# Softmax rows of a windowed attention normalised on GpSimd, and four orders of work moved

### What does this kernel compute?

```python
h = table[tokens] + bias
xn = layernorm(layernorm(h), g, b)
q, k, v = split(xn @ qkv_w)                      # 8 heads x 64
sim = q @ k^T / 8 over windows of 64, one to each side, |i - j| <= 64
light = softmax(sim) @ v @ out_w
# router, for queries and for keys
for 20 steps: a = e * (logk - logsumexp((s + b) / e)); b = -relu(s + a)
scores = exp((s + a + b) / e); idx = top_k(scores, 256)
heavy = attention among the 256 routed rows (rope, one null key)
h = h + light + scatter(heavy, idx, null_q elsewhere)
c = f*c + i*g over the 4 batch entries (forget gate, input gate, tanh)
h = h + tanh(x @ wo^T + c @ uo^T + bo)           # x = layernorm(h)
```

### Which lines change?

GpSimd multiplies the probabilities with the reciprocals of their row sums, before they are transposed; the spreading of the reciprocals is gone, and ScalarE evicts the output by a plain copy. GpSimd's gathers and embedding additions are dealt out between these multiplications, one piece a half tile. In the descent the logarithm with its two table loads stands behind ScalarE's copy of the next input, and VectorE's update at the start of the next tile. SyncE issues a tile's values behind the next stage load and ahead of the row stores. The lists are written in one tile and read back in the next. In the routed attention the state products move from step 26 to the last step.

```diff
+        def gather_piece(pool, b, k):
+
+            r, s = divmod(k % (2 * (KSEL // P)), KSEL // P)
+            at = r * (KSEL // P) + s
+            if k < 2 * (KSEL // P):
+                pool.indirect_dma_start(h_rows[b][:, at, :], None, norm_rows,
+                                        bass.IndirectOffsetOnAxis(ap=sel_idx[:, r * B + b, s:s + 1], axis=0)
+                                        ).then_inc(got_rows[b], 16)
+            else:
+                pool.indirect_dma_start(h_rope[b][:, at, :], None, ap["rope"],
+                                        bass.IndirectOffsetOnAxis(ap=ridx[:, r * B + b, s:s + 1], axis=0)
+                                        ).then_inc(got_rope[b], 16)
...
-            def pe_rbc(pe):
-
-                for c in range(HC):
-                    i = nc.tensor.transpose(ps_b[:, c * P:(c + 1) * P], rwide[:, c, :], ident[:])
-                i.then_inc(rbc_done, 1)
...
-                    pe.wait_ge(exp_done, 2 * g)
+                    pe.wait_ge(norm_done, 2 * g)
                     pe.wait_ge(ptA_ev, 2 * g - 1)
                     pe.wait_ge(ptB_ev, 2 * g - 1)
                     pe_pT(pe, 1)
-
-                    pe.wait_ge(rden_done, g)
-                    pe.wait_ge(v_ev, upto(g + 2))
-                    pe_rbc(pe)
...
-                pe.wait_ge(exp_done, 2 * g + 1)
+                pe.wait_ge(norm_done, 2 * g + 1)
                 pe_pT(pe, 0)
...
                 for h in range(4):
-                    l, e = divmod(h, 2)
-                    at = 4 * e + 2 * u + l
                     i = nc.scalar.activation(prob[:, u, :, h, :], prob[:, u, :, h, :], ACT.Exp, bias=nmx[:, u, h:h + 1], scale=SCALE,
-                                             accum_out=den[:, at:at + 1])
+                                             accum_out=den[:, u, h:h + 1])
...
-            def act_rbc(act, n):
-                act.wait_ge(rbc_done, n)
-                nc.scalar.copy(rbc[:].rearrange("p c j -> p (c j)"), ps_b[:]).then_inc(rbc_ev, 1)
+            def act_oT(act, n):
+                act.wait_ge(pv_done, n)
...
+                nc.scalar.copy(oT[:].rearrange("p (e u) j -> p e (u j)", e=2), ps_cd[:, :, D:2 * D]).then_inc(oT_ev, 1)
...
                     act_ptB(act, 2 * g, 1)
-                    act_rbc(act, g)
                 act_exp(act, 2 * g + 1, 0)
                 if qkv:
                     act_q(act, g + 3, (k + 2) % 4)
+                if past(g):
+                    act_oT(act, g)
...
                 if xt:
                     act_xT(act, g + 4)
+                if extra and extra.act_last:
+                    extra.act_last(act)
...
-            def dve_rden(dve, n):
-
-                dve.wait_ge(exp_done, 2 * n)
-                nc.vector.reciprocal(rden[:], den[:]).then_inc(rden_in, 1)
-                dve.wait_ge(rden_in, n)
-                nc.vector.tensor_copy(rwide[:].rearrange("p c (e d) -> p (c e) d", e=2),
-                                      rden[:].rearrange("p (h o) -> p h o", o=1).broadcast_to([P, H, DH])).then_inc(rden_done, 1)
+            def dve_rden(dve, n, u):
+
+                dve.wait_ge(exp_done, n)
+                nc.vector.reciprocal(rden[:, u, :], den[:, u, :]).then_inc(rden_done, 1)
+
+            def pool_norm(pool, n, u):
+
+                pool.wait_ge(rden_done, n)
+                rows = prob[:, u, :, :, :]
+                nc.gpsimd.tensor_tensor(rows, rows, rden[:, u, :].rearrange("p (o h q) -> p o h q", o=1, q=1)
+                                        .broadcast_to([P, 3, 4, DH]), ALU.mult).then_inc(norm_done, 1)
...
-            def dve_oT(dve, n):
-                dve.wait_ge(pv_done, n)
-                dve.wait_ge(rbc_ev, n)
-                nc.vector.tensor_tensor(oT[:].rearrange("p (e u) j -> p e (u j)", e=2), ps_cd[:, :, D:2 * D],
-                                        rbc[:].rearrange("p (e u) j -> p e (u j)", e=2), ALU.mult).then_inc(oT_ev, 1)
...
-                if past(g):
-                    dve_oT(dve, g)
+                dve_rden(dve, 2 * g + 1, 0)
                 dve_max(dve, 2 * g + 2, 1, mask)
                 if extra and extra.dve_2:
                     extra.dve_2(dve)
-                dve_rden(dve, g + 1)
+                dve_rden(dve, 2 * g + 2, 1)
...
+            def descend_update(dve, i):
+
+                base = i * DS
+                dve.wait_ge(ln_done, i + 1)
+                dve.wait_ge(v, base + 1)
...
+                nc.vector.tensor_copy(carry[:, 15:16], mk[:, 0:1]).then_inc(diff_ready, 1)
...
-                e.act_early, e.dve_2, e.act_mid, e.dve_5 = exps, sums, logs, update
+                e.act_early, e.dve_2, e.act_last = exps, sums, logs
+                if i:
+                    e.dve_1 = lambda dve: descend_update(dve, i - 1)
...
-                if g == T_LISTS + 1:
+                if g == T_LISTS + 2:
...
                     sp_v(sp, 1)
+                    sp_v(sp, 2)
                     for g in range(NT):
-                        if g + 2 <= NT:
-                            sp_v(sp, g + 2)
                         if g < NT - 3:
                             if (g + 3) % EB == 0 or g == 0:
                                 sp.wait_ge(xn_saved, 16 * ((g + 3) // EB + 1))
                             sp_stage(sp, g + 3, g + 3)
                         if g == 0:
                             sp_xn(sp, 1)
+                        if g + 3 <= NT:
+                            sp_v(sp, g + 3)
...
-                            sp_lists(sp)
+                            sp_lists_out(sp)
+                        if g == T_LISTS + 1:
+                            sp_lists_back(sp)
...
+                    for n in range(FIRST, FIRST + 2):
+                        pool_gather(pool, n + 1, (n + 1) % 2)
+                        pool_add(pool, n, n % 2, 0, EB)
+
+                    def embed(half):
+
+                        n, piece = FIRST + 2 + half // 3, half % 3
+                        if n >= NB:
+                            return
                         if n + 1 < NB:
-                            pool_gather(pool, n + 1, (n + 1) % 2)
-                        pool_add(pool, n, n % 2)
-                    pool.wait_ge(part_max, 1)
-                    nc.gpsimd.partition_all_reduce(smax[:], smax1[:], P, bass.bass_isa.ReduceOp.max).then_inc(all_max, 1)
-
-                    pool.wait_ge(idx_ready, 1)
-                    pool.wait_ge(hn_saved, NB * 16)
-                    pool.wait_ge(xn_saved, NB * 16)
-                    for b in range(B):
-                        gather_routed(pool, b, h_rows[b], h_rope[b])
+                            if piece == 0:
+                                pool_ids(pool, n + 1, (n + 1) % 2)
+                            for k in ((0, 1), (2,), (3,))[piece]:
+                                pool_fetch(pool, (n + 1) % 2, k)
+                        pool_add(pool, n, n % 2, (0, 0, 2)[piece], (0, 2, 4)[piece])
+
+                    def fetch_routed(half):
+
+                        for at in range(3 * half, min(3 * half + 3, 8 * B)):
+                            gather_piece(pool, at // 8, at % 8)
+                    for g in range(NT):
+                        for u in range(2):
+                            pool_norm(pool, 2 * g + u + 1, u)
+                            embed(2 * g + u)
+                            if g == T_MAX and u == 1:
+                                pool.wait_ge(part_max, 1)
+                                nc.gpsimd.partition_all_reduce(smax[:], smax1[:], P, bass.bass_isa.ReduceOp.max).then_inc(all_max, 1)
+                            if g == T_LISTS + 3 and u == 0:
+                                pool.wait_ge(idx_ready, 1)
+                                pool.wait_ge(hn_saved, NB * 16)
+                                pool.wait_ge(xn_saved, NB * 16)
+                            if g >= T_LISTS + 3:
+                                fetch_routed(2 * (g - T_LISTS - 3) + u)
+                    for half in range(2 * (NT - T_LISTS - 3), 11):
+                        fetch_routed(half)
...
-                if step == 26:
-                    names.append(("state", 0))
                 if step >= 7 and (step - 7) % HC == 0:
                     names.append(("out", (step - 7) // HC))
+                if step == LAST - 1:
+                    names.append(("state", 0))
```

More of the change, by code:

```diff
@@ L189, in light @@
             probT = st("probT", [P, 2, 6, P])
-            den = st("den", [P, H])
-            rden = st("rden", [P, H])
+            den = st("den", [P, 2, 4])
+            rden = st("rden", [P, 2, 4])
             vn = st("vn", [P, 2, 2, HC * DH])
-            rwide = st("rwide", [P, HC, P])
-            rbc = st("rbc", [P, HC, P])
             oT = st("oT", [P, HC, P])
@@ L214, in light @@
             pv_done, oT_ev, rden_done = sem("l_pv_done"), sem("l_oT_ev"), sem("l_rden_done")
-            rbc_done, rbc_ev = sem("l_rbc_done"), sem("l_rbc_ev")
-            rden_in = sem("l_rden_in")
+            norm_done = sem("l_norm_done")
```

(57 more changed lines are left out.)

### What did one profiled run look like?

How to read it: one execution, slowest core, us unless ns; L and a number is a source line. 1 busy time by engine, 2 the same in 40 slices (tenths; PEclk the granted TensorE clock), 3 DMA queues, 4 the chain that set the end, 5 groups by cost and what they waited for, 6 DMA issues and landing times. The chain is left out here.

```text
span 1451.6 us, 36858 instructions
## 1 busy us (share of the span) xinstructions
PE 1356.2 (93%) x14470; PEld 1004.1 (69%) x14470; DVE 869.6 (60%) x3341; ACT 737.6 (51%) x2091; POOL 275.0 (19%) x308
## 2 busy tenths in 40 slices
PE   5788999999999999999989997999799999999996
PEld 4677888888888888888878884555444645546444
DVE  5778788876566665676765455565445435545322
ACT  2666677776777777645443554445321312313212
POOL 6787000000000000000000340234350330511102
PEclk9899999999999999999999999999899999999998
DMA  7444232323111111111101221001140120420101
GB/s 203 139 141 130 58 93 93 93 93 93 29 29 35 35 35 30 28 35 35 33 25 25 68 67 62 2 15 27 28 78 0 60 56 0 93 23 14 44 0 58
DMA packets 74819, 80.13 MB, mean 55 GB/s; under 512 B 16672, under 2 KB 68256, under 8 KB 74528
## 3 DMA queue, kind: packets, MB, share of 16 engines
q1 hardware_dynamic: 67232, 58.47, 13.7%
q0 software_dynamic: 7424, 19.41, 6.4%
HBM read 34.84 MB, written 26.23 MB: 42 GB/s over the span
## 5 line engine op out<-in xcount | busy, mean ns | idle before, releaser
L453 ACT ACTIVATE prob<-prob,nmx 128x192 f32<-128x192 f32 x512 | 226.4, 444 | 145.2 <-DVE nmx L496 145.1
L288 PE MATMUL ps_a<-xT,wqkv 128*128 128x128 f32 x2048 | 268.4, 286 | 23.4 <-ACT xT L431 20.1
L288 PEld LDWEIGHTS ps_a<-xT,wqkv 128*128 128x128 f32 x2048 | 247.0, 197 | 35.6 <-ACT xT L431 26.3
L1820 ACT ACTIVATE fgates<-fps_g,fbias 128x512 f32<-128x512 f32 x96 | 62.2, 686 | 243.1 <-PE fps_g L1764 125.3
L1753 PE MATMUL fps_g<-fxT,fw 128*128 128x512 f32 x384 | 170.8, 602 | 8.4 <-DVE fxT L1846 4.9
L492 DVE CUSTOM_DVE_ANT_0 prob<-ps_sim,masks 128x192 f32<-128x192 f32 x512 | 151.8, 353 | 5.8 <-issue 5.7
L1753 PEld LDWEIGHTS fps_g<-fxT,fw 128*128 128x128 f32 x384 | 73.3, 193 | 100.4 <-issue 95.5
L1764 PE MATMUL fps_g<-fcT,fw 128*128 128x512 f32 x288 | 125.6, 593 | 0.0
L356 PE MATMUL ps_cd<-wo,oT 128*128 128x256 f32 x512 | 121.2, 380 | 0.8 <-DVE oT L520 0.8
L297 PE MATMUL ps_b<-wqkv,xT 128*128 128x512 f32 x256 | 120.8, 594 | 0.0
L325 PE MATMUL ps_pT<-ident,prob 128*128 128x128 f32 x768 | 109.9, 279 | 4.5 <-DVE probT L500 3.8
(11 more groups left out here) (248 smaller groups left out, 2379.8 us busy)
## 6 DMA issues: line engine op xcount, KB each, us to landing
vw<-vn SPq DMA_DIRECT2D x256, 64.0 KB
norm_rows<-h_wqo SPq DMA_DIRECT2D x16, 512.0 KB
light_rows<-h_rows SPq DMA_DIRECT2D x16, 512.0 KB, 3.2
out<-fy SPq DMA_DIRECT2D x32, 256.0 KB, 2.1
stage<-light_rows SPq DMA_DIRECT2D x61, 128.0 KB, 2.6
fw<-in_ffn_w SPq DMA_DIRECT2D x1, 2048.0 KB, 7.4
wqkv<-in_wqkv SPq DMA_DIRECT2D x3, 512.0 KB, 4.7
h_wkv<-in_table,idc POOLq DMA_INDIRECT x64, 3.9
```

Source lines behind the costliest of these rows:

```text
L288: i = nc.tensor.matmul(ps[:, m * P:(m + 1) * P], wqkv[:, c, col + m * P:col + (m + 1) * P], xT[:, c, :], start=(c == 0), stop=(c == DC - 1))
L453: i = nc.scalar.activation(prob[:, u, :, h, :], prob[:, u, :, h, :], ACT.Exp, bias=nmx[:, u, h:h + 1], scale=SCALE, accum_out=den[:, at:at ...
L1820: nc.scalar.activation(gates[:, q, :], ps_g[:, m * 3 + q, :], ACT.Tanh if q == 2 else ACT.Sigmoid, bias=(bias if b else bias0)[:, q, m:m + ...
```

### How long did it take before?

| | |
|---|---|
| time, median of 3 runs | 1447.8 us (1441.1 to 1451.78) |
| profiled execution: time, span | 1453.77 us, 1451.6 us |
| TensorE matmul busy | 1356.2 us (93%) |
| VectorE, ScalarE, GpSimd busy | 869.6, 737.6, 275.0 us |
| TensorE busy, 36 to 100 us | 52.70 of 64 us |
| TensorE busy, 100 to 200 us | 93.23 us |
| TensorE busy, 400 to 500 us | 98.60 us |
| TensorE busy, 700 to 800 us | 93.44 us |
| GpSimd busy, 400 to 800 us | 0 us |
| mean granted clock | 0.98 |

### What happened to the run time?

New time over old: 1.0235, so slower.

The kernel became slower: 1481.0 us against 1444.5 us, medians of four runs each, ratio 1.0235 (95% interval 1.0199 to 1.0272). The profiled executions took 1479.55 and 1453.77 us; that of before was some 9 us above its median, so the traces show 26 of the 36.6 us.

A forecast was written before the change was run, and what follows sets the result against it. The prediction took TensorE to bound the attention sweep of 64 tiles. Its terms, -8 +3 -12.5 -1 +1.5, summed to -17 us, giving 1431 us, range 1412 to 1450.

The forecast's parts named there:

- the 21 embedding tiles -8 us: Embedding tiles: they also wait for ScalarE, so a gain of only 0.4 us each was counted, 8 us in all.
- the swap of one 0.6 us copy for another: ScalarE in each tile: one 0.6 us copy replaces another, while VectorE loses the wide copy and the scaled eviction.
- the embedding pieces fit in between: GpSimd's queue: embedding pieces of about 2.5 us fit between the multiplications, which just fit after the reciprocals.
- The loop of input copy, two loads, probT copy and value products: Descent tiles: loads behind the input copy close a loop of about 13.1 us, so 20 tiles cost 3 us more.
- Search, selection and later tiles: Search, selection and the last tiles: a gain of 0.55 us each, 23 tiles, 12.5 us in all.
- the 0.60 us of transposes: TensorE in each tile: removing four transposes that spread the reciprocals saves 0.60 us, 38 us over 64 tiles.
- +1.5 forecast with the state products: Behind the last tile: late gathers and the state products cost 1.5 us.
- Values issued earlier and lists split: Values issued earlier and split lists: a gain of 1 us together.
- the multiplication's length: GpSimd's two multiplications of 128x768: about 1.6 us, or 2.3 us at the rate of its additions beside a busy VectorE.
- its fit: Second half of a shortened tile: transposes come some 3.2 us after the exponentials, so reciprocal and multiplication just fit.
- The forecast of a slower kernel: Whole sweep: 3 us multiplication, about 0.7 us late each tile, plus descent: 1465 us; slower by over 1% had chance 0.10.

### Why was the prediction wrong?

Measured: 1481.0 against 1444.5 us. The main cause is not the multiplication on GpSimd, which takes 1467 ns and held TensorE up for 8.6 us in the whole trace. It is what was put into queues around it, and most of all one copy on ScalarE, whose place alone was worth 16.4 of the 36.6 us. The traces show 26 of these 36.6 us, as the profiled execution before was a long one; where the other 10 lie is open.

**The largest term: ScalarE's new output copy in the embedding tiles.** The prediction gave the 21 embedding tiles -8 us; the trace shows +14.9 us. It called the swap of one 0.6 us copy for another even. The old copy needed only four transposes, the new one waits for the value products, and behind it in the same queue stand the square root, its two table loads and the second half's exponentials. With this copy alone moved behind the exponentials the kernel took 1464.6 us, 16.4 us less, and the stretch of these tiles fell from 348.3 to 328.8 us, below the 333.5 us of before. Of the 19.5 us of that stretch 10.2 are idle time of TensorE and 9.3 are longer matmuls: the waits were followed by a lower granted clock, 0.95 against 0.99 with the copy late. The Trainium skill, page "ScalarE: Activation LUTs", section "What ACT_TABLE_LOAD costs", gives about 1283 ns for a load and about 1380 ns of drain with it; the traces agree with the 1.28 us, and show the function's row 0.01 us behind the load, with no room for that drain.

**GpSimd's additions beside VectorE.** The prediction said that the embedding pieces fit in between, which is true of GpSimd's own time and left out what they do to VectorE. Before, GpSimd had finished them by 140 us; now they lie in 18 tiles. With the additions left out (and the copy late) the dot products fell from 544 to 427 ns and the same stretch by 17.4 us, to 311.4 us. How much of the change's own loss this is can't be read from it, as the kernel before paid for the same additions in its first tiles: by the 9th addition onto the residual it stood at 180.3 us, the change at 179.2. From there to the 21st the kernel before took 153.1 us, the change 169.1, the change with the copy late 157.8, and with the additions left out too 149.1. The Trainium skill, page "SBUF — State Buffer", section "SBUF: two separate sides", says that a VectorE operation with two SBUF inputs and a GpSimd operation that reads SBUF exclude each other for a whole instruction. The traces agree: the dot products, with two SBUF inputs, grew beside the additions, and the mask and the copy of the probabilities, which read PSUM, kept 352 and 682 ns.

**The reduction over the partitions, +5.2 us, was not in the sum.** It starts 5.8 us after GpSimd's last operation; VectorE waited 4.8 us for its result, and TensorE 4.0 us for VectorE's copy behind it. Before, its setup rows (MODIFY_POOL_CONFIG) stand at 140.3 us, right behind GpSimd's last addition, and it started at once when its input came at 329.1 us; in the change they stand at 347.3 us, behind a multiplication. That GpSimd multiplies again only 8.2 us after it held up nobody on TensorE in this trace. With a constant in its place the first descent tile fell from 17.9 to 12.1 us. The page "GPSIMD Engine Reference" of the Trainium skill, section "Instruction dispatch", gives approximately 6 us for the first call of a freshly loaded kernel; the 5.8 us agree.

**Descent: right in its time, wrong in its bound.** The loop of input copy, two loads, probT copy and value products was forecast at 13.1 us a tile and came to 13.00, so the twenty tiles cost 1.1 us, not 3. But TensorE was not the limit there before: with the logarithm put back and the four transposes still gone the tile took 12.94 us, just as before, and TensorE waited 0.61 us in each for the input copy behind the loads. A busy share of 98% hid a closed loop through ScalarE. With the old normalisation and the logarithm moved the tile was 13.45 us, so there the move is what hurt. That kernel, with the old normalisation and all the moved orders of work, took 1461.4 us, 14.6 more than its runs of before.

**The last update of the descent, +4.5 us, was not in the sum.** Moved into the next tile, it has no tile to hide in at the first search tile: logarithm, update, scores and test stand bare between two tiles, 18.84 instead of 14.36 us, and 14.40 with the logarithm put back.

**Search, selection and later tiles: -10.4 forecast for 19 of the 23 tiles, -6.8 measured.** The other four are the first search tile above and the last three below. The step that failed is taking the 0.60 us of transposes as the gain: search tiles went from 13.04 to 12.82 us, plain tiles from 12.33 to 11.89, and three of the four selection tiles did not change. What holds the search tile was not tried.

**The end of the block: +1.5 forecast with the state products, +9.7 measured.** Gathers stand ahead of and behind the last multiplications, and the next block starts 8.2 us after GpSimd's last operation. The last three tiles grew from 25.3 to 28.2 us, and the time behind the last addition from 0.7 to 7.5 us. Without the rope gathers that time fell back to 0.7 us and the kernel to 1473.9 us, so the gathers are what costs there; the tiles stayed at 27.6 us. With four gathers a half tile instead of three the kernel stayed at 1481.2 us: the 8.2 us came behind a multiplication as well, and the last tiles gave back most of what the end won. The 8.2 us are there without the reduction too; what GpSimd does in them stays open.

**Values issued earlier and lists split, -1 forecast: nothing.** With the old normalisation and all the moved orders the embedding stretch took 333.7 us against 333.5. The blocks behind became 2.8 us shorter there, so the state products, forecast as a cost, look like a small gain; they were not moved back alone.

The terms that held are the multiplication's length and, up to the last three tiles, its fit: 6.3 of its 8.6 us lie in those. The forecast of a slower kernel, a multiplication of 3 us that is always late, was the wrong danger. The prediction priced the work that moved; it did not go down each engine's queue to ask what stands behind a new wait.

### What carries over to other kernels?

When an operation is replaced by one of the same length, compare what it waits for, and read what stands behind it in its engine's queue, above all table loads: that was worth 16.4 us here. An engine that was idle hid its own slow starts, its end of block and its interference; before work with a deadline is put on it, list everything slow that it does and give each a place where nobody waits. A busy share of 98% is no proof that TensorE sets a tile: look for a loop through another engine as long as the tile.

### What did the runs show of the hardware?

- GpSimd's reduction over the partitions started 5.8 us after its last operation, and an ordinary multiplication 8.2 us after it.
- From GpSimd's last operation in a block to its first in the next 8.2 us passed, behind a gather or a multiplication, with or without that reduction in the block. Without the rope gathers it was 8.7 us, where ScalarE may have set the start.
- Two-input VectorE operations of 128x256 went from 427 to 544 ns (copy late) or 596 ns (the change) on average between 200 and 310 us, beside GpSimd's additions, gathers and multiplications, some to 1.0 us.
- In the change, after TensorE had waited 2.3 us for the input copy in a long embedding tile, its 16 matmuls of 128x128 took 3.52 instead of 2.05 us. The granted clock of 311 to 316 us was 0.66, and 1.00 (2.4 GHz) from 317 to 320 us.
